# Six of 64 products with the small weights made stationary and transposed later, and loads of the second pass issued earlier

**Profile.** How to read it: one execution, slowest core, us unless ns; L and a number is a source line. 1 busy time by engine, 2 the same in 40 slices (tenths; PEclk the granted TensorE clock), 3 DMA queues, 4 the chain that set the end, 5 groups by cost and what they waited for, 6 DMA issues and landing times.

```text
span 350.2 us, 5573 instructions
## 1 busy us (share of the span) xinstructions
PE 344.6 (98%) x2091; PEld 221.6 (63%) x2091; DVE 269.3 (77%) x288; ACT 137.2 (39%) x128; POOL 40.6 (12%) x144
## 2 busy tenths in 40 slices
PE   8999999999999999999999999999999999999996
PEld 7999999999999944444444444444444444444443
DVE  0666999677777767878787878778787878787876
ACT  2455555455555332323333332323232333333230
POOL 4222222155642100000000000000000000000000
PEclk9999999999999999999999999999999999999999
DMA  7999999999998135999999999999999999999874
GB/s 261 416 409 410 411 416 419 414 417 420 416 418 342 62 119 183 334 409 366 359 370 355 373 343 378 355 375 351 380 356 370 307 300 311 290 319 382 314 277 180
DMA packets 33428, 119.79 MB, mean 342 GB/s; under 512 B 3713, under 2 KB 3970, under 8 KB 33410
## 3 DMA queue, kind: packets, MB, share of 16 engines
q1 hardware_dynamic: 33408, 119.55, 92.4%
q10 hardware_dynamic: 2, 0.00, 0.0%
HBM read 78.64 MB, written 40.89 MB: 341 GB/s over the span
## 4 chain that ended last, share of the span: by engine, by line
PE 91%; DMA 5%; DVE 1%; ACT 0%; SPq 0%; issue 0%; POOLq 0%; POOL 0%; ACTq 0%; DVEq 0%
PE ps_o L385 63%; PE ps_y L363 27%; DMA slots<-in_x 5%; PE ps_o L363 1%; DVE y_max L488 0%; PE ps_o L349 0%; ACT slots L441 0%; PE ps_y L422 0%; PE ps_o L422 0%; SPq L227 0%; DVE all_max L476 0%; DVE slots L542 0%; PE ps_o L343 0%; POOL w_sel L309 0%; SPq L237 0%
## 5 line engine op out<-in xcount | busy, mean ns | idle before, releaser
L385 PE MATMUL ps_o<-w_qt,x_q 128*128 128x512 f16 x1000 | 216.2, 379 | 0.3 <-DVE x_q L550 0.3
L385 PEld LDWEIGHTS ps_o<-w_qt,x_q 128*128 128x128 f16 x1000 | 97.8, 98 | 118.5 <-PE ps_o L349 0.7
L446 ACT ACTIVATE x_q<-slots,scal 128x1024 int16<-128x1024 f32 x60 | 68.9, 1149 | 138.4 <-PE ps_o L385 138.4
L363 PE MATMUL ps_y<-w_sel,slots 128*128 128x128 f32 x1008 | 114.4, 276 | 1.1 <-DMA slots<-in_x 0.8
L363 PEld LDWEIGHTS ps_y<-w_sel,slots 128*128 128x128 f32 x1008 | 113.2, 192 | 2.2 <-issue 1.3
L542 DVE SCALAR_TENSOR_TENSOR slots<-ps_o,scal,slots 128x1024 f32<-128x1024 f32 (+1 forms) x65 | 82.1, 1263 | 41.5 <-PE ps_o L385 41.1
L488 DVE TENSOR_REDUCE y_max<-slots 128x1 f32<-128x1024 f32 x61 | 74.3, 1220 | 30.8 <-ACT slots L441 30.6
L441 ACT ACTIVATE slots<-ps_y 128x1024 f32<-128x1024 f32 x61 | 62.5, 1024 | 53.4 <-PE ps_y L363 51.1
L535 DVE TENSOR_TENSOR slots<-slots 128x1024 f32<-128x1024 f32 x64 | 77.9, 1218 | 1.3 <-DMA slots<-in_x 1.3
L309 POOL COPY w_sel<-slots 64x64 f32 x128 | 30.3, 236 | 74.3 <-PE ps_y L363 60.9
L528 DVE TENSOR_SCALAR x_q<-x_q 128x1024 f16<-128x1024 int16 x62 | 26.0, 419 | 0.7 <-ACT x_q L446 0.7
(11 more groups left out here) (32 smaller groups left out, 19.5 us busy)
## 6 DMA issues: line engine op xcount, KB each, us to landing
slots<-in_x SPq DMA_DIRECT2D x124, 512.0 KB, 6.5
out<-slots SPq DMA_DIRECT2D x63, 512.0 KB, 6.4
y_dram<-slots SPq DMA_DIRECT2D x14, 512.0 KB, 11.4
slots<-y_dram SPq DMA_DIRECT2D x14, 512.0 KB, 7.3
slots<-in_ffn_wt SPq DMA_DIRECT2D x8, 512.0 KB, 10.6
slots<-in_x SPq DMA_DIRECT2D x4, 256.0 KB, 4.0
slots<-in_cond_w SPq DMA_DIRECT2D x1, 512.0 KB, 3.5
slots<-in_ffn_b SPq DMA_DIRECT2D x1, 512.0 KB, 3.6
```

Source lines behind the costliest of these rows:

```text
L363: last = pe.matmul(y_at(p)[:, c * P:(c + 1) * P], slots[:, x_slot(p), c * P:(c + 1) * P], w_sel[:, p % SELS, :], start=True, stop=True)
L385: return pe.matmul(ps_o[:, buf, half_out], weights[:, c * P:(c + 1) * P].bitcast(F16), w_qt[:, c, half_out], start=(c == 0), stop=(c == TC ...
L446: act.activation(x_q_of(n), y, ACT.Copy, scale=scal[:, 1:2]).then_inc(s_round, 1)
```

**Timings so far.**

| | before |
|---|---|
| time, median of 3 runs | 352.11 us (352.1 to 352.44) |
| the profiled execution: its own time / span | 351.91 us / 350.2 us |
| TensorE busy | 344.6 us (98%) |
| VectorE busy | 269.3 us (77%) |
| ScalarE busy | 137.2 us (39%) |
| GpSimd busy | 40.6 us (12%) |
| DMA | 119.79 MB, mean 342 GB/s |
| chain that ended last | PE 91%, DMA 5%, DVE 1% |
| granted TensorE clock | full speed in all 40 slices of the span |

**Reference program.**

```python
# x: (128, 64, 1024) f32, condition: (128,) ints in 0..15, weights: (16, 64, 64)
# weight: (1024, 1024) with [o, i], bias: (1024,)
y = jnp.einsum('bct,bcd->bdt', x, weights[condition])
input_scale  = jnp.maximum(jnp.max(jnp.abs(y)) / 448.0, 1e-12)
y_q = jnp.round(jnp.clip(y / input_scale, -448.0, 448.0))
weight_scale = jnp.maximum(jnp.max(jnp.abs(weight)) / 448.0, 1e-12)
weight_q = jnp.round(jnp.clip(weight / weight_scale, -448.0, 448.0))
out = x + (jnp.einsum('bsi,oi->bso', y_q, weight_q) * (input_scale * weight_scale) + bias)
```

**Patch.** For six pairs (4, 12, 20, 28, 36, 44), y is computed with W as the stationary operand, in four matmuls of 512 columns, each on a 64 x 64 quarter of the array; x of these pairs is loaded from a second input, `x_half`, laid out with (half of t, c) on the partitions. Their y comes out with (b, d) on the partitions and has t along the free axis. In pass 2 it is rounded 11 steps before its product into a buffer of its own, clipped, transposed by eight TensorE instructions into PSUM six steps before, and copied back to its slot three steps before. The six take steps 20, 27, 34, 41, 48 and 55 of pass 2. From step 19 on, x of pass 2 goes where the result of 16 steps before lay and is loaded 6 steps ahead instead of 3; spilled y's come back to slots of kept ones that have been rounded. GpSimd writes the four blocks of W of a flipped pair to `w_pair`, and rounds the large weight between selections. TensorE's loops of pass 2 are unrolled.

```diff
...
+    flipped = list(range(4, 48, 8))
+    kept = [p for p in range(PLACED) if p not in spilled and p not in flipped]
...
+    CYCLE = 16
+    CYCLE_AT = AHEAD + 1 + CYCLE
     order = [PAIRS - 3, PAIRS - 2, PLACED, PAIRS - 1] + list(range(PLACED + 1, PAIRS - len(IN_PSUM))) + kept + spilled
-    FIRST_BACK = PAIRS - N_SPILL
-    def after_store(j):
-        return 2 + 5 * j // 2
+    for k, p in enumerate(flipped):
+        order.insert(20 + 7 * k, p)
+    flip_steps = [order.index(p) for p in flipped]
+    emptied = [n for n in range(CYCLE_AT - 1, PAIRS) if order[n] in kept]
+    back_at = [emptied[j * len(emptied) // N_SPILL] for j in range(N_SPILL)]
+    FLIP_ROUND = 11
+    FLIP_TURN = 6
+    FLIP_COPY = 3
+    def rounds(n):
+        return sum(k not in flip_steps for k in range(n + 1))
...
+    in_x_q = [n for n in range(PAIRS) if n not in flip_steps and n != AHEAD]
     def y_before(n):
...
     def result_before(n):
-        return n - 3 if AHEAD < n <= AHEAD + 2 else n - 16 if n >= LAST else None
+        return n - 3 if AHEAD < n <= AHEAD + 2 else n - CYCLE if n >= CYCLE_AT else None
...
-        return x_slot2(after_store(n - FIRST_BACK)) if n >= FIRST_BACK else y_slot(order[n])
+        return y_slot2(back_at[spilled.index(order[n])]) if order[n] in spilled else y_slot(order[n])
...
+        w_pair = consts[:, 3 * P:4 * P]
         def x_q_of(n):
-            return x_q_ahead if n == AHEAD else x_q[:, n % 2, :]
+            return x_q_ahead if n == AHEAD else x_q[:, in_x_q.index(n) % 2, :]
+        def turned(k):
+            return slots[:, y_slot2(flip_steps[k]), 0:BANK].bitcast(F16)
...
+        ps_turn = ps_y[:, 1, 0:BANK].bitcast(F16)
...
+                rows = x_half[flipped.index(p)] if p in flipped else x_rows[p * P:(p + 1) * P, :]
+                sp.dma_start(slots[:, p % RING, :], rows).then_inc(s_xload[p % RING], 16)
...
-                m = after_store(j)
-                sp.wait_ge(s_stored[m % RING], 16 * (m // RING + 1))
-                sp.dma_start(slots[:, x_slot2(m), :], y_dram[j * P:(j + 1) * P, :]).then_inc(s_yback[j % 4], 16)
+                sp.wait_ge(s_round, rounds(back_at[j]))
+                sp.dma_start(slots[:, y_slot2(back_at[j]), :], y_dram[j * P:(j + 1) * P, :]).then_inc(s_yback[j % 4], 16)
             sp.wait_ge(s_sel, PAIRS)
             load_x(PAIRS - 1)
             sp.wait_ge(s_y, RING + PAIRS)
             sp.dma_start(bias, ffn_b.rearrange("(a o) -> a o", a=1).broadcast_to([P, O])).then_inc(s_bias, 16)
             load_again(AHEAD)
+            loaded = AHEAD + 1
             for n in range(PAIRS - 1):
-                if AHEAD <= n < PAIRS - 3:
-                    load_again(n + 3)
-                store(n)
                 if n < AHEAD:
-                    load_again(n + 3)
-                for j in range(N_SPILL):
-                    if after_store(j) == n - LAG:
-                        y_back(j)
+                    store(n)
+                ahead = n + 3 if n + 3 < CYCLE_AT else n + 6
+                while loaded <= min(ahead, PAIRS - 1):
+                    load_again(loaded)
+                    loaded += 1
+                if n >= AHEAD:
+                    store(n)
+                if n in back_at:
+                    y_back(back_at.index(n))
...
+                        for g in range(2):
+                            if g == h or (flip and q == 0):
+                                rows, cols = slice(g * C, (g + 1) * C), slice(h * D, (h + 1) * D)
+                                block_w = w_all[rows, bass.ds(idx[2 * (q % 2) + h], 1), :].rearrange("p a d -> p (a d)")
+                                last = pool.tensor_copy(w_pair[rows, cols] if flip and q == 0 else w_sel[rows, q, cols],
+                                                        block_w)
                     last.then_inc(s_sel, 1)
+                    if chunks and q % 2 == 1:
+                        pool.wait_ge(s_sel, group * SELS + q + 1)
+                        round_w(chunks[q // 2])
...
-            with pool.Fori(1, W_GROUP) as group:
-                select(group)
+            with pool.Fori(0, (W_GROUP - 1) // 2) as two:
+                select(two * 2 + 1, flip=True)
+                select(two * 2 + 2)
...
+                if p in flipped:
+                    for g in range(2):
+                        for h in range(2):
+                            rows, cols = slice(g * C, (g + 1) * C), slice(h * D, (h + 1) * D)
+                            last = pe.matmul(y_at(p)[cols, g * BANK:(g + 1) * BANK], w_pair[rows, cols],
+                                             slots[rows, p % RING, h * BANK:(h + 1) * BANK], start=True, stop=True,
+                                             tile_position=(g * C, h * D))
+                    last.then_inc(s_y, 1)
+                    return
...
-            def product_waits(turn, r):
-                pe.wait_ge(s_fin, turn * RING + (r + 1))
-                pe.wait_ge(s_xq, turn * RING + (r + 1))
-            def product(turn, r, weights):
-                product_waits(turn, r)
+            def product_waits(n):
+                pe.wait_ge(s_fin, n + 1)
+                if n in flip_steps:
+                    pe.wait_ge(s_flcopy, flip_steps.index(n) + 1)
+                else:
+                    pe.wait_ge(s_xq, rounds(n))
+            def turn(k):
+                pe.wait_ge(s_ident, 1)
+                pe.wait_ge(s_flclip, k + 1)
+                if k == 0:
+                    pe.wait_ge(s_round, rounds(order.index(PAIRS - 1)))
+                else:
+                    pe.wait_ge(s_flcopy, k)
                 for c in range(TC):
-                    for n in range(HALVES):
-                        last = product_half(r % 2, n, c, weights)
+                    chunk = slice(c * P, (c + 1) * P)
+                    last = pe.transpose(ps_turn[:, chunk], x_q_ahead[:, chunk].bitcast(F16), ident_half[:, :])
+                last.then_inc(s_turned, 1)
+            def product(n):
+                if n + FLIP_TURN in flip_steps:
+                    turn(flip_steps.index(n + FLIP_TURN))
+                product_waits(n)
+                weights = turned(flip_steps.index(n)) if n in flip_steps else x_q_of(n)
+                for c in range(TC):
+                    for half in range(HALVES):
+                        last = product_half(n % 2, half, c, weights)
                 last.then_inc(s_main, 1)
             pe.wait_ge(s_warm, 1)
...
                 for n in range(HALVES):
                     last = product_half(0, n, c, x_q_of(0))
             last.then_inc(s_main, 1)
-            for r in range(1, RING):
-                product(0, r, x_q_of(r))
-            with pe.Fori(1, TURNS - 1) as turn:
-                for r in range(RING):
-                    product(turn, r, x_q[:, r % 2, :])
-            for r in range(RING - 1):
-                product(TURNS - 1, r, x_q[:, r % 2, :])
-            product_waits(TURNS - 1, RING - 1)
+            for n in range(1, PAIRS - 1):
...
+                if n in in_x_q[2:]:
+                    act.wait_ge(s_main, 2 + in_x_q[in_x_q.index(n) - 2] + 1)
...
+                if n + FLIP_ROUND in flip_steps:
+                    k = flip_steps.index(n + FLIP_ROUND)
+                    if k == 0:
+                        act.wait_ge(s_main, 2 + AHEAD + 1)
+                    else:
+                        act.wait_ge(s_turned, k)
+                    act.activation(x_q_ahead, slots[:, y_slot2(flip_steps[k]), :], ACT.Copy, scale=scal[:, 1:2]
+                                   ).then_inc(s_flround, 1)
+                if n + FLIP_COPY in flip_steps:
+                    k = flip_steps.index(n + FLIP_COPY)
+                    act.wait_ge(s_turned, k + 1)
+                    act.activation(turned(k), ps_turn, ACT.Copy).then_inc(s_flcopy, 1)
...
+                if n + 2 not in flip_steps:
+                    clip(n + 2)
                 add_bias(n + 1)
+                if n + FLIP_ROUND in flip_steps:
+                    dve.wait_ge(s_flround, flip_steps.index(n + FLIP_ROUND) + 1)
+                    dve.tensor_scalar(x_q_ahead.bitcast(F16), x_q_ahead, -Q_MAX, Q_MAX, ALU.max, ALU.min
+                                      ).then_inc(s_flclip, 1)
...
+    pairs = np.asarray(x).reshape(-1, 2, x.shape[1], 2, x.shape[2] // 2)[4:48:8]
+    x_half = pairs.transpose(0, 3, 2, 1, 4).reshape(len(pairs), 2 * x.shape[1], x.shape[2])
...
```

More of the change, by code:

```diff
@@ L21, with adaln_ffn_kernel @@
 HOLD = 6
-LAG = 3
-def adaln_ffn_kernel(nc: bass.Bass, x, cond, cond_w, ffn_wt, ffn_b, out):
+def adaln_ffn_kernel(nc: bass.Bass, x, x_half, cond, cond_w, ffn_wt, ffn_b, out):
     B, C, T = x.shape
@@ L49, in adaln_ffn_kernel @@
     spilled = [13 + 8 * k // 3 for k in range(14)]
-    kept = [p for p in range(PLACED) if p not in spilled]
+    flipped = list(range(4, 48, 8))
+    kept = [p for p in range(PLACED) if p not in spilled and p not in flipped]
     N_SPILL = len(spilled)
-    assert len(kept) == SLOTS - RING
```

(67 more changed lines are left out.)

**Outcome.** Run time went up by 0.62%.

| | before | after |
|---|---|---|
| time, median | 351.99 us (6 runs) | 354.10 us (6 runs, 353.91 to 354.49) |
| ratio to before | | 1.0062, 95% interval 1.0052 to 1.0072 |
| the profiled execution: its own time / span | 351.91 / 350.2 us | 354.23 / 352.5 us |
| TensorE busy | 344.6 us | 344.7 us |
| first product of pass 2 starts | 125.98 us | 125.64 us |

The change makes the kernel 2.1 us slower. The two positions in the table come from the chains of waits: pass 1 ends 0.34 us sooner, pass 2 is longer by 222.13 - 219.45 = 2.68 us, and the difference, 2.34 us, is that of the spans (2.3 us). The 2.68 us are the firm part: every profile of a kernel with the six pairs' transposes has them.

The account below looks back on a forecast made before the run. TensorE was taken to bound both passes, pass 1 only just, beside saturated DMAs. 352.1 - 1.2 (late flips) + 4 (transposes) = 354.9 us with full overlap, 358.8 neighbours only, 366.9 serial; named 356.5, range 353.0 to 366.0.

Parts of the forecast that it names:

- pass 1 takes back what the early flips save: Pass 1: time saved before the load that ends at 62.6 us is taken back by that load, DMAs being saturated.
- pass 2 has no slack for the transposes: Pass 2: 219.45 us for 1016 matmuls, 0.216 us each, without slack; it gains 48 transposes of 128 columns.
- three ways in which the four quarters of the array might overlap: Flipped y in pass 1: 0.9 us with all four quarters at once, 2.25 with only neighbours overlapping, 3.6 serial.
- neighbours only: Pass 1: a quarter's two records follow each other, a y takes five records, 2.25 us; six flips cost 2.7, total 358.8.
- one after another: Pass 1: a flipped y's eight records run serially, 3.6 us; 10.8 us added, total 366.9 us.
- the sum for full overlap: Whole kernel, all four quarters at once: 352.1 - 1.2 for late flips + 4 for transposes = 354.9 us.
- the transposes: Pass 2: 48 transposes at 0.054 us each by columns, at most 0.098 by weight load; 2.6 to 4.7 us, likely 4.
- the saving of the two late flips: Pass 1, pairs 36 and 44, after the load: about 0.6 us saved per flip, 1.2 us together.
- The way to the other side: Both passes: full overlap, unheld loads, six flips saving 0.9 us each (5.4), transposes costing 2.6; 349.3 us, chance of faster 0.1.

**Why the prediction was wrong: the direction held, three sizes did not.**

The main cause: the change puts 48 transposes of 128 columns into pass 2, which is one unbroken stretch of TensorE, and there they cost their full 2.7 us (8 in 0.45 us, six times). What it takes out of TensorE in pass 1 hardly reaches the end of that pass, as saturated DMAs hold it and GpSimd holds pair 36: 0.34 us in the profiles of the two kernels, of a pass that moved by 0.7 us between two executions of the same code. The time went from 352.0 to 354.1 us. With the transposes of five pairs left out and everything else kept the kernel took 352.14 us; with the six y's computed as before and the transposes kept it took 354.52 us, so the six y's computed in quarters (the flips) are worth 0.4 us by the medians, and by the intervals not above about 1.3.

- **Right: pass 1 takes back what the early flips save.** The forecast was that all that is saved ahead of the load that TensorE waited for near 62 us is lost to that load. TensorE goes on from it at 62.74 us before and 62.86 us after; over six profiles it does so at 62.34 to 62.95 us without the four early flips and at 62.40 to 63.58 us with them. With only the last two pairs flipped the kernel took 354.44 us, where full value for the other four would have made it 355.8 (354.1 + 4 x 0.42). With the bytes of the spills halved in both kernels, that wait went and the cost of the change fell from 2.1 to 1.26 us. What the loads cost the kernel before was put too low, though. The 0.73 us that TensorE stood idle from 62 to 80 us, read as the price of that load, are 0.43 us for the load and 0.29 for GpSimd at pair 36, and with the spills halved the stretch from pair 1 to pair 34 shrank by 1.24 us.
- **Right: pass 2 has no slack for the transposes, and the rest of the change there is free.** Earlier loads, the unrolled loop, and more rounding, clipping and copying left the stretch at its old length once the transposes were out: 219.89 us with one pair's transposes left, against 219.45 us before.
- **Wrong: the time was set between three ways in which the four quarters of the array might overlap** (all at once 354.9 us, neighbours only 358.8, one after another 366.9; 356.5 was named). This step failed, and it carries most of the miss: 1.6 of the 2.4 us between 356.5 and 354.1 are what was added to the sum for full overlap, and no row was given for how much. The quarters do run together: of the eight records of a flipped y four start at 27.92 us and four at 28.40, and all take 1.02 us, where neighbours only would be 2.25 and serial 3.6. The Trainium skill states it on the page "TensorEngine Tiling (Array Packing)", section "Key Properties": different tiles can execute weight loads and matmuls in parallel. The trace agrees for f32 in quarters of 64 x 64.
- **Wrong in size: the transposes.** They were put at 4 us, between 0.054 us a piece by columns and 0.098 by the weight load. They took 0.056 us each, 2.7 us in all, close to the price by columns. The weight loads of 0.098 us each overlapped one another: eight of them show 0.65 us busy, begun ahead of the transposes under the last matmul of 512 columns.
- **Wrong in size: the saving of the two late flips.** Forecast 1.2 us, but from pair 34 to pair 45 they won 0.4 us. A flip that waits for nothing else saves 0.42 us and not 0.6, since the pitch from pair 12 to pair 13 is 1.37 us. The mechanism was the one forecast, that the next y waits for the PSUM buffer that ScalarE copies in 1.02 us. The rest of the 1.37 us is about 0.27 us from the last ordinary matmul's turn to the start of the copy, and 0.10 from its end to the next y. The flip of pair 36 gave nearly nothing, and this wait the forecast had at nothing. GpSimd builds that pair's W only once VectorE has the scale of the large weight, four blocks instead of two, and the time from pair 34 to pair 36 grew from 4.03 to 4.58 us. Computing that scale one pair sooner took the wait away and still gave only 0.2 us by the medians (353.94 us), as ScalarE then stood 2.27 us at pair 54 for the store of a spilled y, and TensorE behind it for 0.96 us.
- **The way to the other side did not come about.** It asked for full overlap and transposes at 2.6 us, which both came true, and for early flips that the loads do not hold, which did not. Even with the spills halved the changed kernel (351.88 us) stayed behind the old one (350.62 us): six flips at 0.42 us are 2.5 us at best, and the transposes cost 2.7. So the exchange does not pay in this kernel even where nothing but the PSUM buffer is waited for. What it would do with more such buffers was not run.

What stays open: in the five profiles of the new program and its variants in which it can be read, pair 1 started at 8.26 to 8.99 us, and in the two of the old one at 7.98 and 8.07. TensorE waited for the first loads of x there, and no run isolates why they came later. Since a load sets the pace later, pair 31 started within 0.2 us of the old time in the changed kernel despite it.

**What to carry to other kernels.**

Work that moves from a stage that another resource paces to a stage that the engine itself fills is paid in full where it arrives and hardly credited where it left; price the two ends by different rules. A saturated DMA stage holds more than one consumer: look not only for the load that the busy engine waits for, but also for the store whose buffer the next copy needs, and put down where each lets go, in both kernels. When a saving per item looks good, take it from the pitch between neighbours (13.90 us for eight pairs) and not from the item's own rows (1.02 us), as the wait for a buffer and the gaps on either side do not stand in them. And before a part of one execution's timeline is read as a gain (0.34 us here), look how far that part moves between executions of the same code (0.7 us between two here).

**What the runs showed of the hardware that was not expected.**

- Four f32 matmuls on 64 x 64 quarters, 512 columns each and eight records, took 1.02 us in all; each record is shown with 0.59 to 0.64 us. The long record is no measure of what it adds. Where no PSUM buffer was waited for, the next matmul on the whole array started 1.02 us after the first on a quarter (74.29 and 73.27 us), so going back to the whole array cost nothing that can be seen.
- A transpose of 128 x 128 fp16 between long matmuls adds 0.056 us, while its own record shows 219 ns. The Trainium skill, page "TensorE: Matmul & The Clock Gate", Part 4 on the transpose, gives about 275 ns for one of 128 x 128 in bf16 in a kernel's context; as the price of one more in a row, this trace has a fifth of that. The granted clock stayed at 1.00, the 2.4 GHz level, in the windows with the transposes.
- Unrolling the 768 matmuls of a loop (six turns of eight products) changed nothing in their pitch: 112 records take 24.17 us, 0.216 us each, the same as the 219.45 / 1016 of the looped program.
